# VectorE's one-hots behind other steps of the single product, and two units of A moved by two portions

### Which function is being tuned?

```python
h_self = input @ W_self.T + b_self
H_all = jnp.einsum('rod,nd->rno', W_rel, input) + b_rel[:, None, :]     # 16 weight matrices
msg_to_heads = H_all[rel, tails]
msg_to_tails = H_all[rel + R, heads]
agg = segment_sum(msg_to_heads, heads, N) + segment_sum(msg_to_tails, tails, N)
out = relu(h_self + agg)
x = layernorm(x + out)
```

### Which lines change?

TensorE's list `P2` has unit a1 after portion 2 and a2 after portion 7 (before, after 4 and 9). VectorE no longer follows that list but one of its own, `DVE_STEPS`: the one-hots that follow a0 come behind the take of h0, those of a1 behind h1, of a2 behind h3, of a3 behind h5 and of a4 behind h7; before, its order was a0 h0 h1 a1 h2 h3 a2 h4 a3 h5 h6 a4 h7. ScalarE writes unit 1 out before the four high parts of the weight sums, and unit 2 before the first half of the next weights.

```diff
-P2 = [("a", 0), ("h", 0), None, ("h", 1), ("a", 1), None, ("h", 2), None, ("h", 3), ("a", 2), ("h", 4), None,
+P2 = [("a", 0), ("h", 0), ("a", 1), ("h", 1), None, None, ("h", 2), ("a", 2), ("h", 3), None, ("h", 4), None,
       ("a", 3), ("h", 5), None, ("h", 6), ("a", 4), None, ("h", 7), None]
+
+DVE_STEPS = [("h", 0), ("a", 0), ("h", 1), ("a", 1), ("h", 2), ("h", 3), ("a", 2), ("h", 4), ("h", 5), ("a", 3),
+             ("h", 6), ("h", 7), ("a", 4)]
...
                     unit(0)
                     late_bias(rnd, k, odd)
                     late_high(rnd, k, odd, 0)
+                    unit(1)
                     for j in range(4):
                         t_high(rnd, k, odd, j)
-                    unit(1)
                     late_high(rnd, k, odd, 1)
+                    unit(2)
                     next_w((0, 1))
-                    unit(2)
                     next_w((2, 3))
                     unit(3)
                     late_high(rnd, k, odd, 2)
...
-                    for what, j in filter(None, P2):
+                    for what, j in DVE_STEPS:
                         if what == "a":
                             if j + 2 < NB + ahead:
                                 one_hots(rnd * UPR + u + j + 2, u + j + 2, (up + j) % 2)
```

### What did one profiled run look like?

The page is one execution under the profiler, slowest core; times in us unless marked ns, Lnnn a source line. Parts: engine busy times, 40 slices in busy tenths (PEclk is TensorE's granted clock), DMA queues, the critical chain, the costliest instruction groups (busy, mean ns, idle before and its releaser), DMA issues.

```text
span 439.2 us, 8773 instructions
## 1 busy us (share of the span) xinstructions
PE 428.7 (98%) x2510; PEld 238.9 (54%) x2510; DVE 323.8 (74%) x706; ACT 212.0 (48%) x453; POOL 225.7 (51%) x209
## 2 busy tenths in 40 slices
PE   8999999999999999998999999999999999999995
PEld 5445554555455455545665665565565566566544
DVE  4998889888989997787847766676774776765144
ACT  5477767776776557133523522432352352153433
POOL 5147667666762003925539726744852973675200
PEclk9999999999999999999999999999999999999999
DMA  8844232233123327213302322312031141921011
GB/s 277 290 73 110 96 123 39 107 98 121 47 100 104 119 46 154 33 28 64 107 17 45 120 31 39 110 30 51 17 112 29 41 126 17 157 30 31 15 46 73
DMA packets 38037, 35.96 MB, mean 82 GB/s; under 512 B 30335, under 2 KB 30716, under 8 KB 35950
## 3 DMA queue, kind: packets, MB, share of 16 engines
q1 hardware_dynamic: 32942, 30.66, 27.9%
q10 hardware_dynamic: 2592, 4.72, 3.6%
q0 software_dynamic: 2464, 0.11, 0.5%
HBM read 27.54 MB, written 1.38 MB: 66 GB/s over the span
## 4 chain that ended last, share of the span: by engine, by line
PE 87%; DVE 9%; issue 2%; DVEq 1%; ACT 1%
PE bank L1175 30%; PE bank L1335 28%; PE bank L1311 13%; DVE oh L1022 7%; PE bank L1359 5%; PE bank L1216 5%; PE bank L1196 2%; PE bank L1239 2%; PE bank L1247 1%; PE bank L1185 1%; DVE t L959 1%; PE bank L1203 1%; DVE oh L1017 1%; DVE acc L940 0%; ACT acc L670 0%
## 5 line engine op out<-in xcount | busy, mean ns | idle before, releaser
L1335 PE MATMUL bank<-Hb 128*128 (+1 forms) x700 | 164.7, 379 | 0.0
L1175 PE MATMUL bank<-whl,XT 128*128 128x512 f16 x600 | 141.7, 378 | 0.0
L1335 PEld LDWEIGHTS bank<-Hb 128*128 128x128 f16 x700 | 68.2, 98 | 65.2
L1022 DVE TENSOR_SCALAR oh<-iota,edges 128x210 f16<-128x210 f16 x240 | 99.1, 481 | 0.0
L565 POOL DMA_INDIRECT table<-code_i,table_at x76 | 75.7, 996 | 43.7 <-issue 43.7
L1175 PEld LDWEIGHTS bank<-whl,XT 128*128 128x128 f16 x600 | 56.5, 97 | 55.5
L491 POOL TENSOR_TENSOR Hb<-t,Hb 128x512 f32 (+1 forms) x30 | 34.7, 1156 | 94.1 <-ACT Hb L684 94.1
L684 ACT ACTIVATE Hb<-t 128x512 f32 (+1 forms) x30 | 18.9, 630 | 114.4 <-DVE t L959 59.5
L1017 DVE TENSOR_TENSOR oh<-iota,edges 128x768 f16<-128x768 f16 x40 | 48.8, 1219 | 29.1 <-PE bank L1216 29.1
L497 POOL TENSOR_TENSOR whl<-wf,whl 128x512 f16<-128x512 f32 x28 | 36.3, 1318 | 35.0 <-ACT whl L661 34.8
L1080 DVE TENSOR_TENSOR Hb<-bank,Hb 128x512 f16<-128x512 f32 x50 | 34.5, 691 | 14.6 <-ACT Hb L756 14.4
(11 more groups left out here) (112 smaller groups left out, 450.9 us busy)
## 6 DMA issues: line engine op xcount, KB each, us to landing
wf<-in_w_dram SPq DMA_DIRECT2D x16, 1024.0 KB
bias<-in_b_dram ACTq DMA_DIRECT2D x17, 256.0 KB, 3.3
table<-code_i,table_at POOLq DMA_INDIRECT x76
wf<-in_w_dram SPq DMA_DIRECT2D x2, 512.0 KB, 7.1
acc<-in_xt_dram SPq DMA_DIRECT2D x1, 1024.0 KB, 5.7
Hb<-in_x_dram SPq DMA_DIRECT2D x1, 1024.0 KB
out_dram<-Hb SPq DMA_DIRECT2D x4, 256.0 KB
Hb<-in_xt_dram SPq DMA_DIRECT2D x3, 320.0 KB, 5.0
```

The source lines that it names most:

```text
L1022: last = v.tensor_scalar(oht[:, par, j, :], iota1[:, 0:TW], edges[:, 1, ds(c, 1)], None, ALU.is_equal)
L1175: last = nc.tensor.matmul(dest[:, :], XT[:, k, xh, m * P:(m + 1) * P], whl[:, wslot, wh, k * D:(k + 1) * D], start=(k, xh, wh) == mm[0] an ...
L1335: last = nc.tensor.matmul(bank[nb][:, :], lhs[:, kb, nb * P:(nb + 1) * P], Hb[:, ds(slots[d], 1), kb, hl, :].rearrange("p a d -> p (a d)") ...
```

### How long did it take before?

| | before |
|---|---|
| median of 3 runs | 440.39 us (440.11 to 441.05) |
| profiled execution | 440.94 us, span 439.2 us |
| TensorE (PE) busy | 428.7 us, 98% |
| VectorE (DVE) busy | 323.8 us, 74% |
| GpSimd (POOL) busy | 225.7 us, 51% |
| ScalarE (ACT) busy | 212.0 us, 48% |
| the chain that ended last | PE 87%, DVE 9% |
| idle time of TensorE at the steps' matmuls put down to VectorE's takes | 3.7 us, 6 times, longest 1.5 |

### What happened to the run time?

New time over old: 1.0279, so slower.

| | before | after |
|---|---|---|
| median | 440.25 us (439.9 to 441.05, 4 runs) | 452.88 us (451.16 to 453.75, 4 runs) |
| profiled execution | 440.94 us, span 439.2 us | 453.02 us, span 451.3 us |

The ratio is 1.0279 (95% interval 1.0246 to 1.0313): the change makes the kernel 2.8% slower.

The account below looks back on a forecast made before the run. TensorE was taken to run nearly without a break in the six single-product relations, so only breaks could be won: 10.6 us less 4 us gives 6.6 us, 433.8 us. It predicted 433.5 us, between 428.0 and 440.5.

Parts of the forecast that it names:

- the break ahead of h1: TensorE's idle time before step h1, 1.77 us a relation, 10.6 us over six, forecast to go with h0 taken first.
- the one-hots would then take 5.36 us: On VectorE, the one-hots moved behind the take of h0 were priced at 5.36 us, ending 7.0 us after h0's end.
- a break of 0.7 us would open ahead of h2: TensorE: h1's take ends at 8.3 us while h2 could start at 7.5; some 0.7 us, 4 us over six relations.
- the sum: Estimate for the whole kernel: 10.6 us won less 4 us lost gives 6.6 us gained, 433.8 us.
- the 1.6 us after which VectorE was to be through with h0: VectorE's take of h0, forecast to finish at about 1.6 us counted from the end of h0.
- no break would follow behind it: No TensorE break behind the one at h2, the next one-hots being taken as quicker once GpSimd's sums are over.
- The way to a slower time that the prediction named: Every one-hot set takes 5.36 us; h2 waits 0.95, h3 another 2.0 us per relation: 447 us; chance of slower 0.13.

### Why was the prediction wrong?

The kernel became slower, 452.88 against 440.25 us, and not faster (433.5 us forecast), because VectorE makes the one-hots that follow unit a0 between the takes of steps h0 and h1. There they run against GpSimd's low parts, which follow one another without a pause, last 8.0 us (1.11 + 6.85) and hold the take of h1, for which TensorE waits 2.2 to 2.5 us ahead of h2 in five of the six relations that carry a single product. With VectorE's new order alone the kernel took 453.63 us; with the lists of TensorE and ScalarE alone 437.18 us. With the new order kept and only GpSimd's weight sums and their low parts cut to a sixteenth it took 434.55 us, and so did the kernel before with the same cut, 434.58 us. With all work kept and the take of h1 put ahead of those one-hots (and that of h2 ahead of the next) it took 435.53 us.

- **That the break ahead of h1 would go** was right. Its size was wrong. The prediction took 1.77 us of idle time a relation, 10.6 us in all, since it priced step h0 at 1.31 us like the others. But h0 works on 512 columns, twice the others': on the chain that ended last in the kernel after it takes 2.59 to 2.60 us, and the break before is 0.49 us in most relations and 3.7 us over all six. With no work taken out and no wait left at the steps, the kernel gained 3.1 us with the lists of TensorE and ScalarE alone and 4.7 us with h1 taken ahead of the one-hots; where the latter's further 1.0 us comes from is not shown.
- **That the one-hots would then take 5.36 us** is the step that hid the loss. This was their time in the old order, where the four weight sums of GpSimd ran beside them, with 0.18 us between two sums; of the six column one-hots three took 1276 to 1345 ns, and three, in the pauses, 264 to 266 ns. In the new order all six took 1193 to 1284 ns. The prediction took a duration measured under one overlap over into another, although the change itself moves the overlap: behind h0 the one-hots begin 4.9 us after GpSimd's first weight sum and not 0.8 us, and meet the low parts, which leave no pause.
- **That a break of 0.7 us would open ahead of h2**: right place, wrong size: 2.2 to 2.5 us in five relations, 12.0 us. The one-hots took 2.6 us more than the 5.36 in the sum. The other way went the 1.6 us after which VectorE was to be through with h0, a figure worked out from no row; it was through 0.9 us after h0's end.
- **That no break would follow behind it** was right: the next set of one-hots ran with GpSimd standing still, 262 to 267 ns each, and no wait ahead of h3 is recorded.
- **The way to a slower time that the prediction named**, slow one-hots in every set and 447 us, had the one-hots' slowness as the cause but put most of the loss ahead of h3. The waits on record are all ahead of h2, and one slow set in each relation was enough.
- **The clock** was not in the sum. After three of the five breaks the granted clock fell to 0.62 or 0.63 over some 4.5 us, 1.67 us a time and 5.0 us in all, about two fifths of the loss.

Of the 19.1 us between the sum's 433.8 and the measured 452.88 us, the old break priced too high makes 6.9 (10.6 less 3.7), the new break priced too low 8.0 (12.0 less 4) and the clock 5.0. Together that is 19.9 us, 0.8 more than measured.

That VectorE's one-hot and GpSimd's operation stand in each other's way one for one fits the Trainium skill, SBUF — State Buffer, section "Who interferes with whom": "Whoever issues first gets the shared pair for the whole instruction; the other fully blocks". It counts `tensor_scalar`, the operation of the column one-hots, among those that can contend for that pair of ports when their operands meet its conditions. The trace agrees in the durations: 1193 to 1284 ns beside operations of 1.12 to 1.15 us, 262 to 267 ns without them. The lock itself is in no record of these runs. That the pauses of 0.18 us let further one-hots through in the old order is read from the start times and durations of one set, and was not tried by itself.

### What carries over to other kernels?

Before an instruction is moved, look at which other engine works beside it at the new place, and which work of that engine the move itself sets free; a duration from the old place holds for the old overlap only. In a ring of steps that passes through one bank, put the short takes that the next matmul waits for ahead of long work that has slack; here that turned 452.88 into 435.53 us with the same operations. Price each step by its own shape, as the timeline lists it, and not by the commonest one of its line.

### What did the runs show of the hardware?

A VectorE `tensor_scalar` on 128x210 f16 in SBUF became 4.5 times as long (265 to about 1195 ns) beside a row of GpSimd operations without pauses. Of that row the first operation, a weight sum, took 1.76 or 1.81 us where the sums ahead of it took 1.26 or 1.27; the five behind it took 1.12 to 1.15 us. Beside GpSimd operations with 0.18 us between two, every second one of the set took 264 to 266 ns and the others 1276 to 1345 ns.

Breaks of TensorE of nearly the same length had different sequels in the kernel after: behind one of 2.44 us, which ended at 241.48 us, the granted clock fell about a microsecond later to 0.50, the level of 1.2 GHz, and was back at 1.00 by 246.5; behind one of 2.49 us, which ended at 281.90, it stayed at 1.00. Executions of one kernel differ in this: with VectorE's new order alone two took 451.76 and 452.02 us at a mean clock of 0.992, and two 455.23 and 455.71 us at 0.985. What decides it stays open here.
